# Reordering the opening of a fused attention and expert kernel: constants on ScalarE's queue, weights rounded earlier, tables later, a warm-up of TensorE

## The chip, the cores and the metric

The kernel runs on one core of a Trainium2 chip. The metric is the device time of one launch in microseconds (us). The kernel before takes 1062.06 us (median of 3 runs, 1060.74 to 1066.14).

## What is computed

The input x has 8 batches of 512 x 512. For each batch a matrix is picked from 32 by a token, and multiplied in; an RWKV attention (16 heads of 32, chunks of 128 rows here) follows and is added to x; then a reaction-diffusion stencil, and a mixture of 8 experts whose result is added again.

```
w = weights[subjects];  h = einsum('bct,bcd->bdt', x, w)
xx = shift(h) - h;  xk = h + xx*maa_k  (same for v, r, g)
r, k, v = xr@Wr.T, xk@Wk.T, xv@Wv.T;  g = gelu(xg@Wg.T)
per head and chunk: y = (r@k * Wmat) @ v + r@state * wb;  state = ws*state + k*wk @ v
x = x + (groupnorm(y)*ln_w + ln_b) * g @ Wo.T
du = zX*lap_x(x) + zY*lap_y(x) + zR*x*(1-x)
x = x + gate * (relu(du@W1[e] + b1[e]) @ W2[e] + b2[e])   # one of 8 experts a token, capacity 512
```

Wmat (`decay` here) and the powers of the decays (`kpow`, `rpow`, `wpow`) are tables that the kernel computes once from `time_decay` and `time_faaaa`.

## The kernel before

The program is written out engine by engine, in the order in which each engine works, with semaphores between them. `attention_bodies` runs `body(b)` for b = 0 to 9; body b projects batch b, finishes batch b-1 and makes the stencil and the router of batch b-2. The experts follow behind the bodies.

**Precision.** Large products are made from two float32r halves: `split_product` (L487 to L489) multiplies high by high, high by low and low by high. ScalarE rounds the high half, VectorE subtracts it to get the low half. For weights these are `p_high(p)` (L912) and `p_low(p)` (L1208), for p = 0 to 3 (`PV_`, `PK_`, `PR_`, `PG_`: the weights of v, k, r and g) and p = 4 (Wo, `wo_hi` and `wo_lo`). The weights are loaded to borrowed tiles: v's to `att`, k's to `zt`, r's to `x1h`, g's to `kr`, Wo to `wo_raw`.

**Prologue.** SyncE (SP) issues the loads: x and the picked matrix of batch 0 to `xw`, v's weights, 7 loads of constants that count on `s_cst`, 5 on `s_cst2`, and the other four weight matrices. TensorE makes h of batch 0 with plain float32 matmuls from `xw` (L785, in the four LOW banks) and ScalarE copies it out (`h_evac`, `hs`, L878). ScalarE's program begins with a table load and a wait for all seven constants; then come 24 small exponentials (`rate_h`, `rate_p`, 16 of `decay`, `kpow`, 4 of `rpow`, `wpow`), then `p_high(PV_)`. VectorE clears `hs`, `ones`, `du` and others (`s_init`), waits for `s_cst` and `s_cst2`, takes the mean over each head off v's weights (three instructions, `s_wv`), then `p_low(PV_)`.

**Mixing.** 16 tiles t = 4p + tt are mixed for a batch: ScalarE scales (`h_scaled`, L894), VectorE adds the shifted part (`mixed_tile`, L1195), ScalarE rounds (`mix_high`, L904), VectorE subtracts (`mixed_low`, L1201). The rounded tiles lie in a ring of four, so tile t waits until TensorE has used tile t-4. TensorE takes a tile with 12 matmuls, a projection (`project`) with 48: v to the HIGH banks, then k, r and g, each to the LOW banks, where g waits for r's four copies out (`proj_evac`, L943) and r for k's.

**Body 0** interleaves the remaining weights: `p_high` and `p_low` of r behind tile 5, of g behind tile 7, of Wo behind tile 11. `tables(0)` (16 multiplications of `decay` by the mask, L1176) stands on VectorE between the low halves of tiles 13 and the mixing of tile 14; `tables(1)` (16 additions of the bonus on the diagonal, L1182, and 3 small ones) behind tile 15. Behind g's projection the four chunks are worked off: `scores` (L613), `k_transpose` (L626), a quarter of the next batch's h (`cond_tile`, L496), `state_product` (L635), `from_state` (L658) and `from_scores` (L672); VectorE masks the scores with `decay` (L1351) and makes `kdec`.

**GpSimd** waits for `s_cst2` and the tables' exponentials. In body 0 it issues 10 stores of zeros of 1 MB from `du` (`store_zeros`, which first waits for the loads of batch 1 to `xw`), then multiplies r by the powers of its decay (`r_decay(b, c)`, L1619) for chunks 1, 2 and 3, the third of which waits for `from_state` of chunk 1. VectorE waits for the zeros in body 2 only.

`keep_at_work(n)` (L692) is n idle 128-column float32 matmuls of `ones`; it stands in the later bodies and ahead of the experts.

Of the kernel before, what the change touches and what calls it, by code (L numbers as in the profile page):

```python
# [24 lines left out]
P = 128  # L25
# [14 lines left out]
LAST_ROWS = (3, 2, 0, 1)  # L40
LAST_SUMS = (1, 3, 2, 0)
RING = 4
EXP_LN, GELU = "natural_log_exp_and_others", "gelu_and_others"


# [53 lines left out]
def build(nc, x, subj, zxyr, wcond, maa, wproj, wo, decay_heads, decay_rows, bonus, ln_wb, router_w,  # L99
# [3 lines left out]
    with ctx:  # L103
# [277 lines left out]
        def _(sp):  # L381
# [19 lines left out]

            load_xw(Step(0, 0))
            load_p(PV_)
            sp.dma_start(cst[:], consts[:, 0:CW]).then_inc(s_cst, 16)
            sp.dma_start(table_cst, consts[:, CW:CW + 3 * P]).then_inc(s_cst, 16)
            sp.dma_start(rate_h[:, 1, :], decay_heads.to_broadcast([P, H])).then_inc(s_cst, 16)
            sp.dma_start(rate_p[:, 1, :], decay_rows).then_inc(s_cst, 16)
            sp.dma_start(bonus_sb[:], bonus.to_broadcast([P, H])).then_inc(s_cst, 16)
            sp.dma_start(maa_sb[:], maa).then_inc(s_cst, 16)
            sp.dma_start(zs[:], zxyr.to_broadcast([P, 3, B])).then_inc(s_cst, 16)  # L410
            sp.dma_start(lnwb[:], ln_wb).then_inc(s_cst2, 16)
            sp.dma_start(rw_sb[:], router_w.rearrange("(k p) e -> p k e", p=P)).then_inc(s_cst2, 16)
            sp.dma_start(rb_sb[:], router_b.to_broadcast([P, E])).then_inc(s_cst2, 16)
            sp.dma_start(b1_sb[:], b1).then_inc(s_cst2, 16)
            sp.dma_start(trash[:], consts[:, C_TOK:C_TOK + KT]).then_inc(s_cst2, 16)
            for p in range(1, 5):
                load_p(p)
            sp.wait_ge(s_plo, PR_ + 1)

            def halo_above(b):  # L420
# [63 lines left out]
        def _(pe):  # L484
# [294 lines left out]
                from_scores(b, KT - 1)  # L779


            for r in range(KT):
                pe.wait_ge(s_xw[r], 32)
                for m in range(KT):
                    ins = pe.matmul(LOW[m][:], xw[:, 0, r, m * P:(m + 1) * P], xw[:, 1, r, :], start=r == 0,  # L785
                                    stop=r == KT - 1)
                    if r == KT - 1:
                        ins.then_inc(s_cond, 1)
            pe.wait_ge(s_cst, n_cst)
            pe.wait_ge(s_init, 2)  # L790
            attention_bodies(body)


# [62 lines left out]

        @block.scalar
        def _(act):
            act.preload_act_table_set(EXP_LN)
            act.wait_ge(s_cst, n_cst)  # L860

# [50 lines left out]
                act.activation(p_hi[:, p, :, :] if p < 4 else wo_hi[:], p_raw[p], ACT.Copy).then_inc(s_phi, 1)  # L912

            p_high(PV_)
            for m in range(KT):
                h_evac(Step(0, 0), m, LOW[m])

            act.wait_ge(s_not, 1)
            for t in (0, 2):
# [1 line left out]
                h_scaled(Step(0, 0), t + 1)  # L921
                mix_high(Step(0, 0), t)
                mix_high(Step(0, 0), t + 1)
            p_high(PK_)

            def proj_evac(b, p, banks):
                if p == PG_:
# [58 lines left out]
            def body(b):  # L986
                now, before, last = b.exists(), (b - 1).exists(), (b - 2).exists()
                lap = last and now
                if now:
                    h_scaled(b, 4)  # L990
                    h_scaled(b, 5)
                    mix_high(b, 4)
                if before:
                    deviation(b - 1, KT - 2)
                if now:
                    mix_high(b, 5)
                    if not before:
                        p_high(PR_)
                if lap:
                    lap_factor(b - 2, 0)  # L1000
                if now:
                    h_scaled(b, 6)
                    h_scaled(b, 7)
                if lap:
                    lap_factor(b - 2, 1)
                if before:
                    z_high(b - 1, 0)
                if now:
                    mix_high(b, 6)
                if before:  # L1010
                    deviation(b - 1, KT - 1)
                if now:
                    mix_high(b, 7)
                    proj_evac(b, PV_, HIGH)
                    if not before:
                        p_high(PG_)
                    h_scaled(b, 8)
                    h_scaled(b, 9)
                    mix_high(b, 8)
                    mix_high(b, 9)  # L1020
                if before:
                    z_high(b - 1, 1)
                if is_last(b - 1):
                    du_evac(b - 2)
                if before:
                    z_high(b - 1, 2)
                if now:
                    proj_evac(b, PK_, LOW)
                    h_scaled(b, 10)
                    h_scaled(b, 11)  # L1030
                    mix_high(b, 10)
                    mix_high(b, 11)
                if lap:
                    lap_factor(b - 2, 2)
                if before:
                    z_high(b - 1, 3)
                elif now:
                    p_high(4)
                if now:
                    h_scaled(b, 12)  # L1040
                    h_scaled(b, 13)
                    mix_high(b, 12)
                    mix_high(b, 13)
                if lap:
                    lap_factor(b - 2, 3)
                if now:
                    h_scaled(b, 14)
                    h_scaled(b, 15)
                    mix_high(b, 14)
                    proj_evac(b, PR_, LOW)  # L1050
                    mix_high(b, 15)
                if lap:
                    du_evac(b - 2)
                if now:
                    proj_evac(b, PG_, LOW)
                if lap:
                    router_exp(b - 2)
                if is_last(b - 1):
                    lap_factor(b - 1, 0)
                    router_exp(b - 2)  # L1060
                    for n in range(1, KT):
                        lap_factor(b - 1, n)
                    top_edge(b - 1)
                    w_high(Step(0, 0), 1, 0)
                    w_high(Step(0, 0), 1, 1)
                if is_last(b - 2):
                    du_evac(b - 2)
                    router_exp(b - 2)
                if not now:
                    return  # L1070
                for c in range(KT):
                    if c > 0:
                        squares(b, c - 1)
                    if (b + 1).exists():
                        if c == KT - 1:
                            mix_high(b + 1, 0)
                            mix_high(b + 1, 1)
                        h_evac(b + 1, c, LOW[3])
                        if c == KT - 2:
                            h_scaled(b + 1, 0)  # L1080
                            h_scaled(b + 1, 1)
                        if c == KT - 1:
                            h_scaled(b + 1, 2)
                            h_scaled(b + 1, 3)
                            mix_high(b + 1, 2)
                            mix_high(b + 1, 3)
                    if 0 < c < KT - 1:
                        deviation(b, c - 1)
                    if is_last(b):
                        lap_factor(b - 1, c)  # L1090
                        if c == 2:
                            w_high(Step(0, 0), 0, 0)
                            w_high(Step(0, 0), 0, 1)
                    if c == KT - 1:
                        squares(b, c)
# [62 lines left out]
        def _(dve):  # L1158
# [12 lines left out]
            def tables(part):  # L1171
# [4 lines left out]
                    dve.tensor_tensor(d, d, table_cst[:, C_GT:C_GT + P], ALU.mult).then_inc(s_tab, 1)  # L1176
                if part == 0:
                    return
                for h in range(H):
                    d = decay[:, h % G, h // G, :]  # L1180
                    dve.wait_ge(s_tab, 2 + h + 1)
# [218 lines left out]
            def body(b):  # L1400
# [38 lines left out]
                if before:  # L1439
                    z_low(b - 1, 2)  # L1440
                if now:
                    if not before:
                        p_low(4)
                    mixed_tile(b, 12)
                    mixed_tile(b, 13)
                if before:
# [3 lines left out]
                if now:  # L1450
                    mixed_low(b, 12)
                    mixed_low(b, 13)
                    if not before:
                        tables(0)
                    mixed_tile(b, 14)
                    mixed_tile(b, 15)
                if lap:
# [1 line left out]
                if now:  # L1459
                    mixed_low(b, 14)  # L1460
                    mixed_low(b, 15)
                    if not before:
                        tables(1)
                if before and now:
                    residual(b - 1, range(KT))
                if lap:
# [45 lines left out]
                    if is_last(b):  # L1512
                        laplacian(b - 1, c)

            dve.wait_ge(s_cst2, n_cst2)


            wv = p_raw[PV_].rearrange("p k (h n) -> p k h n", n=N)
            dve.wait_ge(s_wp[PV_], 16)
# [3 lines left out]
            dve.wait_ge(s_wv, 2)  # L1523
            dve.tensor_tensor(wv, wv, vmean.unsqueeze(3).to_broadcast([P, KT, H, N]), ALU.subtract).then_inc(s_wv, 1)
            p_low(PV_)
            for t in (0, 2):
                mixed_tile(Step(0, 0), t)
                mixed_tile(Step(0, 0), t + 1)
                mixed_low(Step(0, 0), t)
                mixed_low(Step(0, 0), t + 1)  # L1530
            p_low(PK_)
            attention_bodies(body)


# [57 lines left out]
        def _(pool):  # L1592
# [48 lines left out]
            def body(b):  # L1641
                now, before, last = b.exists(), (b - 1).exists(), (b - 2).exists()
                lap = last and now
                if now and not before:
                    store_zeros()
                if is_last(b - 1):
                    for n in range(KT):
                        vertical(b - 1, n)
# [7 lines left out]
                if lap:  # L1656
                    scatter(b - 2)
                r_decay(b, 3)

            attention_bodies(body)  # L1660


# [58 lines left out]
```

## Time and profile before

| | |
|---|---|
| median of 3 runs | 1062.06 us (1060.74 to 1066.14) |
| the profiled execution's own time | 1058.86 us |
| its span, first to last instruction | 1057.0 us |
| TensorE busy | 979.8 us (93%) |
| VectorE, ScalarE, GpSimd busy | 721.3, 501.8, 138.0 us |
| mean granted TensorE clock | 0.975 |

The profile is of one execution; 1.9 us of its time lie outside the span. A row of a timeline gives the start and the length of a piece, engine (PE is TensorE's matmuls, PEld its weight loads, DVE VectorE, ACT ScalarE, POOL GpSimd, SPq the sync engine's issuing of transfers), line, operation, output and input, shape, count, and in brackets the idle time ahead of it and what ended it. A float32 matmul is recorded as two instructions. TensorE's matmuls overlap: a 512-column one of the split products has a modelled length of 0.39 us and starts 0.23 us behind the one before.

### The profile page before, as it was taken

To read this page: it belongs to the slowest core of one execution; us is meant where nothing else is said; L and a number is where in the kernel's file an instruction comes from. 1 tells how busy PE (TensorE), PEld (TensorE's weight loads), DVE (VectorE), ACT (ScalarE), POOL (GpSimd) and SP (SyncE) were. 2 spreads that over 40 slices of the span, in tenths; PEclk is the share of its full clock that TensorE was granted. 3 is DMA by queue.
4 is the path that set the end of the run, shared out by engine and by line. 5 is a ranking of instruction groups with operands and counts; after the bars stand their busy time and mean duration, and the time that the engine had idled before them with its cause. 6 is when DMAs were issued, how large, how long until landed. Compare 5 with 4: busy or idle time off the path is not lost.

```text
span 1057.0 us, 18639 instructions
## 1 busy us (share of the span) xinstructions
PE 979.8 (93%) x7432; PEld 746.7 (71%) x7432; DVE 721.3 (68%) x1441; ACT 501.8 (47%) x807; POOL 138.0 (13%) x106
## 2 busy tenths in 40 slices
PE   6879999999999999999999999999988399999994
PEld 2666786678677767766785777677867388878883
DVE  2775763785879488857948794887598656475642
ACT  3753762573376238435733762384344044444430
POOL 0003010000200010011002000100202303242422
PEclk9889999999999999999999999999999699999997
DMA  8008404002400420140024004101612264857643
GB/s 265 32 18 318 186 1 140 2 1 81 140 2 1 146 76 1 45 145 32 1 84 138 1 1 161 61 2 54 222 31 95 102 237 91 249 107 235 151 66 40
DMA packets 38980, 99.36 MB, mean 94 GB/s; under 512 B 5890, under 2 KB 6146, under 8 KB 34802
## 3 DMA queue, kind: packets, MB, share of 16 engines
q1 hardware_dynamic: 30034, 70.82, 19.7%
q0 software_dynamic: 8864, 27.40, 9.9%
q8 instruction: 57, 0.93, 0.4%
q14 instruction: 25, 0.20, 0.1%
HBM read 58.23 MB, written 35.78 MB: 89 GB/s over the span
## 4 chain that ended last, share of the span: by engine, by line
PE 61%; DVE 16%; ACT 8%; DMA 7%; issue 4%; SPq 1%; POOL 1%; ACTq 0%; DVEq 0%; POOLq 0%
PE bank L487 13%; PE bank L489 13%; PE bank L488 13%; PE bank L496 8%; DMA xw<-in_wcond 3%; PE bank L613 2%; PE bank L579 2%; PE bank L672 2%; PE bank L658 2%; ACT mix_hi L904 2%; DVE mixed_even L1195 2%; ACT mixed_even L894 2%; DMA w_raw<-in_w 2%; PE bank L680 1%; PE bank L553 1%
## 5 line engine op out<-in xcount | busy, mean ns | idle before, releaser
L487 PE MATMUL bank<-mix_hi,p_hi 128*128 128x512 f32 x384 | 156.1, 406 | 18.4 <-DVE mix_lo L1201 12.9
L489 PE MATMUL bank<-mix_hi,p_lo 128*128 128x512 f32 x384 | 150.5, 392 | 0.0
L488 PE MATMUL bank<-mix_lo,p_hi 128*128 128x512 f32 x384 | 150.3, 392 | 0.0
L496 PE MATMUL bank<-xw 128*128 128x512 f32 x224 | 104.8, 605 | 4.0 <-DMA xw<-in_wcond 4.0
L1619 POOL TENSOR_TENSOR rdec<-kr,rpow 128x512 f32<-128x512 f32 x24 | 31.2, 1323 | 552.4 <-PE bank L579 467.2
L487 PEld LDWEIGHTS bank<-mix_hi,p_hi 128*128 128x128 f32 x384 | 72.7, 189 | 37.3 <-DVE mix_lo L1201 18.0
L1351 DVE TENSOR_TENSOR att<-bank,decay 128x512 f32<-128x512 f32 x128 | 81.3, 682 | 22.5 <-PE bank L613 18.2
L489 PEld LDWEIGHTS bank<-mix_hi,p_lo 128*128 128x128 f32 x384 | 72.5, 189 | 15.6
L488 PEld LDWEIGHTS bank<-mix_lo,p_hi 128*128 128x128 f32 x384 | 72.7, 189 | 12.8
L1669 POOL DMA_INDIRECT out_rows<-res,tok_i x32 | 60.6, 1894 | 145.1 <-DVE res L1567 137.8
L496 PEld LDWEIGHTS bank<-xw 128*128 128x128 f32 x224 | 39.7, 189 | 50.8 <-issue 41.0
L894 ACT ACTIVATE mixed_even<-hs,maa_not 128x512 f32<-128x512 f32 x64 | 46.0, 719 | 54.7 <-DVE mix_lo L1201 54.6
L904 ACT ACTIVATE mix_hi<-mixed_even 128x512 fp32r<-128x512 f32 x64 | 40.4, 630 | 49.1 <-PE bank L496 24.6
L1195 DVE SCALAR_TENSOR_TENSOR mixed_even<-hs,maa_sb,mixed_even 128x512 f32<-128x512 f32 x64 | 48.0, 750 | 22.6 <-ACT mixed_even L894 22.6
L487 PE MATMUL bank<-p_hi,mix_hi 128*128 128x512 f32 x128 | 54.2, 424 | 6.2 <-DVE mix_lo L1201 6.2
L1379 DVE TENSOR_TENSOR w_lo<-w_raw,w_hi 128x2048 fp32r<-128x2048 f32 x16 | 36.6, 2290 | 28.7 <-ACT w_hi L884 21.3
L980 ACT ACTIVATE rdec<-bank 128x512 f32<-128x512 f32 x24 | 14.3, 598 | 84.8 <-PE bank L553 84.8
L1397 DVE SCALAR_TENSOR_TENSOR zt<-yc,lnwb,zt 128x128 f32<-128x128 f32 x128 | 54.0, 485 | 0.0
L1201 DVE TENSOR_TENSOR mix_lo<-mixed_odd,mix_hi 128x512 fp32r<-128x512 f32 x64 | 44.7, 699 | 11.7 <-ACT mix_hi L904 11.7
L487 PE MATMUL bank<-wo_hi,z_hi 128*128 128x512 f32 x128 | 50.9, 398 | 1.6 <-issue 1.6
L489 PE MATMUL bank<-wo_hi,z_lo 128*128 128x512 f32 x128 | 51.0, 398 | 0.0
L487 PE MATMUL bank<-w_hi,ht_hi 128*128 128x512 f32 x128 | 50.8, 397 | 0.0
(185 smaller groups left out, 2161.4 us busy)
## 6 DMA issues: line engine op xcount, KB each, us to landing
w_raw<-in_w SPq DMA_DIRECT2D x16, 1024.0 KB, 13.3
slots<-du POOLq DMA_DIRECT2D x8, 1032.0 KB
rows_sb<-slots SPq DMA_DIRECT2D x8, 1032.0 KB, 7.6
xw<-in_x SPq DMA_DIRECT2D x32, 256.0 KB, 3.1
xw<-in_wcond SPq DMA_DIRECT2D x32, 256.0 KB, 3.5
x1h<-in_x SPq DMA_DIRECT2D x8, 1024.0 KB, 4.9
out_rows<-x1h SPq DMA_DIRECT2D x8, 1024.0 KB, 6.4
x1h<-x1h SPq DMA_DIRECT2D x16, 224.0 KB, 4.0
```

The source lines that it names most:

```text
L487: pe.matmul(dst, lhs_hi, rhs_hi, start=start, stop=False)
L488: pe.matmul(dst, lhs_hi, rhs_lo, start=False, stop=False)
L489: return pe.matmul(dst, lhs_lo, rhs_hi, start=False, stop=stop)
L496: last = pe.matmul(dst[:], xw[:, 0, r, m * P:(m + 1) * P], xw[:, 1, r, :], start=r == 0, stop=r == KT - 1)
L894: act.activation(mixed[t % 2][:], hs[:, tt, 1:T + 1], ACT.Copy, scale=maa_not[:, p, tt:tt + 1]).then_inc(s_scaled, 1)
L904: act.activation(mix_hi[:, t % RING, :], mixed[t % 2][:], ACT.Copy).then_inc(s_mhi, 1)
L1195: dve.scalar_tensor_tensor(m, hs[:, tt, 0:T], maa_sb[:, p, tt:tt + 1], m, ALU.mult, ALU.add).then_inc(s_mixed, 1)
L1201: dve.tensor_tensor(mix_lo[:, t % RING, :], mixed[t % 2][:], mix_hi[:, t % RING, :].bitcast(F32), ALU.subtract).then_inc(s_mix, 1)
L1351: dve.tensor_tensor(att[:, i, :], HIGH[i][:], decay[:, i, :, :].rearrange("p h q -> p (h q)"), ALU.mult).then_inc(s_mask, 1)
L1379: dve.tensor_tensor(w_lo[:, e, w, :, :], w_raw[:, e, w, :, :], w_hi[:, e, w, :, :].bitcast(F32), ALU.subtract).then_inc(s_wlo, 1)
L1397: dve.scalar_tensor_tensor(z_chunk(zt, c)[:, g], yc[:, c % 2, g * P:(g + 1) * P].rearrange("p (q r) -> p r q", r=KT), lnwb[:, 1, g:g + 1], ...
L1669: pool.indirect_dma_start(out, bass.IndirectOffsetOnAxis(tok_i[:, e, r:r + 1], 0), res[:, e, r, :], None, compute_op=ALU.add).then_inc(s_a ...
```

## The change

The diff moves work in the opening and in body 0, and adds 28 matmuls.

- SP no longer issues the seven `s_cst` loads; ScalarE issues them, in another order, as its first instructions, ahead of its table load. SP issues the other four weight matrices right behind v's, and the five `s_cst2` loads behind those.
- TensorE does 28 matmuls of `ones` by `ones` (128 columns, to the HIGH banks) as soon as `ones` is set, ahead of h of batch 0.
- ScalarE rounds k's weights right behind v's, ahead of the copies of h; VectorE makes their low half right behind v's, ahead of the first mixing.
- VectorE's wait for `s_cst2` moves from the head of its program into `tables(1)`.
- `tables(0)` and the low half of Wo move behind the low half of tile 15: there `tables(0)`, `tables(1)`, `p_low(4)` follow one another. ScalarE rounds Wo behind the high half of tile 15.
- GpSimd stores the zeros behind all three `r_decay` of body 0.

```diff
+WARM_UP = 28
@@ sync
             load_xw(Step(0, 0))
             load_p(PV_)
-            sp.dma_start(cst[:], consts[:, 0:CW]).then_inc(s_cst, 16)
...
-            sp.dma_start(zs[:], zxyr.to_broadcast([P, 3, B])).then_inc(s_cst, 16)
+            for p in range(1, 5):
+                load_p(p)
             sp.dma_start(lnwb[:], ln_wb).then_inc(s_cst2, 16)
...
-            for p in range(1, 5):
-                load_p(p)
             sp.wait_ge(s_plo, PR_ + 1)
@@ tensor
+            pe.wait_ge(s_init, 2)
+            for n in range(WARM_UP):
+                pe.matmul(HIGH[n % 4][:, 0:P], ones[:], ones[:], start=True, stop=True)
+
             for r in range(KT):
                 pe.wait_ge(s_xw[r], 32)
...
             pe.wait_ge(s_cst, n_cst)
-            pe.wait_ge(s_init, 2)
@@ scalar
+            act.dma_start(rate_h[:, 1, :], decay_heads.to_broadcast([P, H])).then_inc(s_cst, 16)
+            act.dma_start(rate_p[:, 1, :], decay_rows).then_inc(s_cst, 16)
+            act.dma_start(table_cst, consts[:, CW:CW + 3 * P]).then_inc(s_cst, 16)
+            act.dma_start(cst[:], consts[:, 0:CW]).then_inc(s_cst, 16)
+            act.dma_start(maa_sb[:], maa).then_inc(s_cst, 16)
+            act.dma_start(bonus_sb[:], bonus.to_broadcast([P, H])).then_inc(s_cst, 16)
+            act.dma_start(zs[:], zxyr.to_broadcast([P, 3, B])).then_inc(s_cst, 16)
             act.preload_act_table_set(EXP_LN)
...
             p_high(PV_)
+            p_high(PK_)
             for m in range(KT):
                 h_evac(Step(0, 0), m, LOW[m])
...
-            p_high(PK_)
@@ scalar, body
                     z_high(b - 1, 3)
-                elif now:
-                    p_high(4)
...
                     mix_high(b, 15)
+                    if not before:
+                        p_high(4)
@@ vector, tables
                 if part == 0:
                     return
+                dve.wait_ge(s_cst2, n_cst2)
@@ vector, body
-                    if not before:
-                        p_low(4)
                     mixed_tile(b, 12)
...
                     mixed_low(b, 13)
-                    if not before:
-                        tables(0)
                     mixed_tile(b, 14)
...
                     mixed_low(b, 15)
                     if not before:
+                        tables(0)
                         tables(1)
+                        p_low(4)
@@ vector
-            dve.wait_ge(s_cst2, n_cst2)
...
             p_low(PV_)
+            p_low(PK_)
...
-            p_low(PK_)
@@ gpsimd, body
-                if now and not before:
-                    store_zeros()
...
                 r_decay(b, 3)
+                if not before:
+                    store_zeros()
```

## Rows read from the trace of the kernel before

**Rows 1.** The page, part 1: busy us, share of the span, instructions.
```profile
PE 979.8 (93%) x7432; PEld 746.7 (71%) x7432; DVE 721.3 (68%) x1441; ACT 501.8 (47%) x807; POOL 138.0 (13%) x106
```

**Rows 2.** Timeline of TensorE's matmuls, 0 to 91 us: start, length, what.
```profile
8.43 16.64 PE L785 MATMUL bank<-xw 128*128 128x512 f32 x32 [8.43 <-DMA xw<-in_wcond]
31.25 0.77 PE L487 MATMUL bank<-p_hi,mix_hi 128*128 128x512 f32 x1 [6.18 <-DVE mix_lo L1201]
...
55.09 0.47 PE L487 MATMUL bank<-mix_hi,p_hi 128*128 128x512 f32 x1 [0.39 <-ACT kr L943]
...
71.34 0.77 PE L487 MATMUL bank<-mix_hi,p_hi 128*128 128x512 f32 x1 [5.11 <-ACT kr L943]
...
84.21 1.17 PE L613 MATMUL bank<-kr 32*128 32x128 f32 x32
...
90.52 0.46 PE L635 MATMUL bank<-v_sb,kdec 128*32 128x32 f32 x32
```

**Rows 3.** Timeline of ScalarE, 17 to 73 us.
```profile
17.67 0.22 ACT L862 ACTIVATE rate_h<-rate_h 128x16 f32<-128x16 f32 x1 [15.63 <-DMA zs<-in_zxyr]
...
24.45 1.89 ACT L912 ACTIVATE p_hi<-att 128x2048 fp32r<-128x2048 f32 x1
26.24 2.01 ACT L878 ACTIVATE hs<-bank 128x512 f32<-128x512 f32 x4
...
39.52 0.63 ACT L904 ACTIVATE mix_hi<-mixed_odd 128x512 fp32r<-128x512 f32 x1
...
70.08 0.63 ACT L904 ACTIVATE mix_hi<-mixed_even 128x512 fp32r<-128x512 f32 x1 [3.23 <-DVE mixed_even L1195]
70.62 2.04 ACT L943 ACTIVATE kr<-bank 128x512 f32<-128x512 f32 x4
```

**Rows 4.** Timeline of VectorE, 19 to 78 us.
```profile
19.02 2.29 DVE L1520 TENSOR_REDUCE sq<-att 128x64 f32<-128x2048 f32 x1 [0.76 <-DMA trash<-in_consts]
...
21.57 2.29 DVE L1524 TENSOR_TENSOR att<-att,sq 128x2048 f32<-128x2048 f32 x1
...
61.03 2.29 DVE L1208 TENSOR_TENSOR wo_lo<-wo_raw,wo_hi 128x2048 fp32r<-128x2048 f32 x1 [1.11 <-ACT wo_hi L912]
...
66.01 3.31 DVE L1176 TENSOR_TENSOR decay<-decay,yc 128x128 f32<-128x128 f32 x16
...
73.82 4.28 DVE L1182 SCALAR_TENSOR_TENSOR decay<-cst,bonus_sb,decay 128x128 f32<-128x128 f32 x16
```

**Rows 5.** Stretches: window, us, busy (count), granted clock, DMA share, GB/s.
```profile
34.78:66.23 31.45, 31.06 (x136) 1.00 0.00 1
...
71.34:75.44 4.10, 4.10 (x10) 0.53 0.00 0
```

**Rows 6.** The sync engine's issuing: start, length, transfer.
```profile
5.97 0.43 SPq L400 DMA_DIRECT2D att<-in_wproj x1
...
164.39 0.33 SPq L395 DMA_DIRECT2D xw<-in_x  x1
```

**Rows 7.** Transfers of the first 60 us: count, size, us to landing.
```profile
att<-in_wproj SPq DMA_DIRECT2D x1, 1024.0 KB, 8.4
```

**Rows 8.** The stretch of the other four weights: us, granted clock, DMA share, GB/s.
```profile
17.60:28.50 10.90, 0.95 1.02 378
```

**Rows 9.** Timeline of TensorE's weight loads in h of batch 0.
```profile
9.44 0.34 PEld L785 LDWEIGHTS bank<-xw 128*128 128x128 f32 x1 [0.52 <-issue]
...
12.86 0.34 PEld L785 LDWEIGHTS bank<-xw 128*128 128x128 f32 x1 [0.52 <-issue]
```

**Rows 10.** Sixteen matmuls of `ones` in the last bodies, at full clock.
```profile
752.49 3.74 PE L692 MATMUL bank<-ones 128*128 128x128 f32 x32
```

**Rows 11.** GpSimd's third decay of r in body 0.
```profile
99.75 1.33 POOL L1619 TENSOR_TENSOR rdec<-kr,rpow 128x512 f32<-128x512 f32 x1 [1.04 <-PE bank L658]
```

**Rows 12.** VectorE's same four instructions, beside GpSimd and without it.
```profile
99.60 2.15 DVE L1392 SCALAR_TENSOR_TENSOR yc<-yc,lnwb,sq 128x128 f32<-128x128 f32 x4 [0.34 <-ACT sq L1109]
...
109.03 1.14 DVE L1392 SCALAR_TENSOR_TENSOR yc<-yc,lnwb,sq 128x128 f32<-128x128 f32 x4 [1.51 <-ACT sq L1109]
```

More of the change, by code:

```diff
@@ L403, in _ @@
             load_p(PV_)
-            sp.dma_start(cst[:], consts[:, 0:CW]).then_inc(s_cst, 16)
[L405 to L409, printed above, removed]
-            sp.dma_start(zs[:], zxyr.to_broadcast([P, 3, B])).then_inc(s_cst, 16)
+            for p in range(1, 5):
+                load_p(p)
             sp.dma_start(lnwb[:], ln_wb).then_inc(s_cst2, 16)
```

## The prediction

> **What bounds the kernel now.** I read the page first: TensorE is busy for 979.8 of 1057.0 us [rows 1], so nothing can be won except where it idles or runs at the lower clock. TensorE's timeline comes next, for the stretch that the diff touches. It has three holes up to 84.21 us: 6.18 us ahead of v's projection, 0.39 us ahead of r's and 5.11 us ahead of g's [rows 2]. Behind 84.21 the diff moves only GpSimd's work. The timelines of ScalarE and VectorE then say what each hole waits for.
>
> The first hole is a chain. The last of the seven constants lands at 17.67 us, the exponentials end at 24.45, v's weights are rounded until 26.24, h is copied out until 28.25 [rows 3], and v's projection begins 3.0 us later [rows 2]. VectorE, which waits for `s_cst2`, works on v's weights only from 19.02 us and is done at 23.86 [rows 4], under the exponentials.
>
> The last hole is `tables(0)`: 3.31 us from 66.01 on VectorE [rows 4], in front of the mixing of tile 14. ScalarE stands in front of tile 14's rounding for 3.23 us, until 70.08, and only behind it copies r's banks out, from 70.62 [rows 3]; g's projection waits for the first of these copies. That idle time also costs clock: of the 4.10 us behind 71.34 the mean granted clock is 0.53, that is 1.2 GHz for nearly all of it [rows 5].
>
> **The terms.** At full clock 136 matmuls took 31.06 us, 0.228 each, so a projection of 48 is 10.96 us [rows 5]. A matmul's modelled end lies 0.16 us behind the next one's earliest start (0.39 against 0.23), so a hole costs 0.16 more than its idle time.
>
> *1. Start of v's projection: earlier by 3.2 us.* v's weights are issued at 5.97 and land 8.4 us later, at 14.4 [rows 6, 7]. They stay behind the same loads as before, so I keep 14.4. VectorE's three instructions took 4.84 us from 19.02 to 23.86 [rows 4]; now they end at 19.2. The exponentials take 6.78 us from the constants' landing (17.67 to 24.45, rows 3) and are hidden if the constants land before 12.4; they are now the first thing that ScalarE issues, with nothing ahead of them on its queue. ScalarE rounds v's weights in 1.8 us, until 21.05, then k's until 22.85. k's land in time: 1 MB takes 2.8 us at 378 GB/s [rows 8], so about 17.2. Four copies of h at 1.9 us end at 24.8, and v's projection would begin 3.0 us later, at 27.8. VectorE makes two low halves of 2.29 us [rows 4] behind 21.1 and is free at 25.7, where the first scaled tile is ready at 25.5: 0.2 us more, so 28.0, against 31.25. Without k's rounding in this place the start would be 1.8 us earlier still; it is paid here to free the next stretch.
>
> *2. The warm-up: worth nothing by itself, but needed.* h of batch 0 took 16.64 us [rows 2]. In it four starts from 9.44 to 12.86 are 0.855 us apart [rows 9], twice what 2.4 GHz gives; 32 at 0.43 would be 13.7 us, so 7 went at half clock, 3.0 us. The 28 matmuls of `ones` are 56 instructions. At full clock 32 take 3.6 us [rows 10], 0.11 each, 0.22 at half. They begin near 1.2 us. If the clock rises after as long as it took here (8.43 to about 13.7), 24 go slowly and 32 fast, and they end near 10.1; if it never rises, at 13.7. So h begins up to 1.7 us behind its data (8.43), and ends near 23.8 instead of 25.07. The fourth copy can begin at 24.3, so this end is hidden by 0.5 us. Without the warm-up, 25.07 would push the start by 0.8 us. Bounds: h ends by 22.2 (no cost) or, with a warm-up at half clock throughout, at 27.4 (costs 3.1).
>
> *3. The hole ahead of r's projection goes: 0.55 us* (0.39 + 0.16). Between v's start and k's copies out, ScalarE and VectorE had to round k's weights one behind the other, 1.9 + 2.3 us. That leaves the loop, but the ring gives back most: tile 5 was rounded at 39.52, 8.27 us behind v's start [rows 3, 2]; now TensorE's second tile must be used first, 24 matmuls with 8 at half clock, 7.1 us behind the start. What follows is unchanged, so it comes 1.2 us earlier against TensorE and the hole closes with 0.6 to spare.
>
> *4. The hole ahead of g's projection goes: 5.27 us* (5.11 + 0.16). With Wo's rounding (1.9 on ScalarE and 2.29 on VectorE) and `tables(0)` out of the way, tile 14's rounding waits only for TensorE to use tile 10, and r's copies follow each bank at once, 0.5 us each against 0.68 us of product a bank.
>
> *5. No half clock in g's projection: 1.9 us.* It took 12.87 us from 71.34 to 84.21 [rows 2] against 10.96.
>
> *6. What is moved must fit under g's projection.* v's start 28.0, k's end 51.4, r's end 62.4, g's end 73.3. Tile 15's low half is done at 64.3. Behind it stand 3.31 + 4.28 + about 0.45 + 2.29 [rows 4]: VectorE is free at 74.6. It is wanted for five operations of about 0.6 us in front of the second `scores`, which follow `state_product`, 6.3 us behind g's end [rows 2]: it may come as late as about 77.0. Covered by 2.4 us; with that cover gone each us late is a us lost. `s_cst2` and Wo land before 35 us and are waited for much later.
>
> *7. GpSimd's order: nothing.* `r_decay` 3 ends at 101.08 [rows 11], so about 90.2 in the new time, which is where the zeros begin to be issued. About 10.5 MB at 378 GB/s is 28 us, until 118. The next loads to `xw` are due at 164.39 [rows 6] less 10.9, at 153.5.
>
> Sum: 3.2 + 0.55 + 5.27 + 1.9 = 10.9 us. Behind 84.21 TensorE works through with holes that hang on other stages' own work, so the shift is carried to the end. The profiled execution took 1058.86 us, so 1048.0. It is 3.2 us below the median of the three runs, but the mean of all four is 1061.95; from 1062 I forecast **1051.0 us**.
>
> A rule speaks against point 6, and a row agrees with it. Four normalizing instructions of VectorE took 2.15 us beside a GpSimd operation of 1.33 us and 1.14 us without one [rows 12]: 1.0 us lost. By the Trainium skill (SBUF — State Buffer, Who interferes with whom) a VectorE instruction with two SBUF inputs and a GpSimd instruction that reads SBUF hold the shared port one at a time. By that rule both early decays of r would stop VectorE outright.
>
> **The rivals.**
> *A, as above:* 1051.0; own range 1048 to 1054. Chance 0.70.
> *B, v's projection starts no earlier.* The 0.4 MB of constants now run beside the loads of `xw` and v's weights; if these land 3 us later, or the warm-up stays slow, the start stays near 31.2. For it: loads can fill the 16 transfer engines, as they do a little later [rows 8]; against: the same bytes had to land by 14.4 before. 1062 - 7.7 = 1054.3. Chance 0.13.
> *C, the hole ahead of g stays*, because r's copies wait for another link of the chain. Terms 4 and 5 are lost: 1062 - 3.75 = 1058.3. Against it: the row names VectorE's mixing, and 3.31 us of tables explain the 3.23 us. Chance 0.06.
> *D, VectorE's tail is late.* Decays 1 and 2 of r now run from about 63 us, beside tile 15 and the tables, and cost VectorE up to 2 x 1.33 = 2.7 us. It is free at 77.3 instead of 74.6, 0.3 behind 77.0; if the low half of Wo suffers too, 1 us. 1051.3 to 1052. Chance 0.08.
> *E, slower: the zeros hold up the loads of batch 2.* Their 28 us begin near 90 and have 35 us to spare. Only if they moved at under 165 GB/s would they reach 153.5, and to end above 1067 they would have to hold the loads 16 us beyond that, at 130 GB/s. Chance 0.03.
>
> **The numbers.** A measurement of this kernel can tell 0.5%, 5.3 us, from no change. A, D and nearly all of B lie beyond that: faster 0.90. C is within: 0.07. E: 0.03. Downwards, term 1 could be 1 us larger, and no half clock ahead of v's first 8 matmuls would give 1.8 more; with the spread of the runs 1047. Upwards B and its spread give 1055.5. This holds A, B and D, 0.9 less their tails.
>
> **What would show it.** In the new profile v's projection starts at 28.0, r's without a hole near 51.4, g's without a hole near 62.4, and `scores` near 73.3; the span is 1046. The first `xw` matmul is at 9 to 10 us and its weight loads are 0.43 us apart from the first. VectorE's low half of Wo ends between 74.6 and 77.3, and the zeros are issued near 90. The forecast is wrong if k's weights land behind 21 us (ScalarE would stand in front of h's copies), if ScalarE needs far over 0.6 us for a transfer's issue, or if r's copies again begin behind the end of r's projection.

## The result and the profile after

The changed kernel takes 1059.02 us (median of 13 runs, 1056.22 to 1061.67) against 1062.23 (13 runs): a ratio of 0.9964, 95% interval 0.9953 to 0.9976. It is faster by 3.2 us, where 11 were forecast. The profiled execution shows nothing of even that: its span is 1057.2 us against 1057.0.

The opening went nearly as forecast. These are TensorE's rows of the changed kernel that answer to [rows 2], up to the `state_product` of chunk 0.

```profile
1.10 8.75 PE L778 MATMUL bank<-ones 128*128 128x128 f32 x56 [1.10 <-DVE base L1165]
10.29 14.00 PE L783 MATMUL bank<-xw 128*128 128x512 f32 x32 [0.43 <-DMA xw<-in_wcond]
29.93 0.76 PE L481 MATMUL bank<-p_hi,mix_hi 128*128 128x512 f32 x1 [5.64 <-DVE mix_lo L1206]
...
75.16 1.17 PE L607 MATMUL bank<-kr 32*128 32x128 f32 x32
...
81.45 0.46 PE L629 MATMUL bank<-v_sb,kdec 128*32 128x32 f32 x32
```

Between 29.93 and 75.16 no row has an idle time: the holes ahead of r's and g's projections are gone, and `scores` begins 9.05 us earlier than at 84.21. ScalarE and VectorE show the two ends of that stretch.

```profile
21.23 1.91 ACT L916 ACTIVATE p_hi<-att 128x2048 fp32r<-128x2048 f32 x1 [2.91 <-DVE att L1525]
23.05 1.89 ACT L916 ACTIVATE p_hi<-zt 128x2048 fp32r<-128x2048 f32 x1
24.85 2.04 ACT L882 ACTIVATE hs<-bank 128x512 f32<-128x512 f32 x4
...
62.35 2.64 ACT L947 ACTIVATE kr<-bank 128x512 f32<-128x512 f32 x4
```
```profile
16.35 2.29 DVE L1521 TENSOR_REDUCE sq<-att 128x64 f32<-128x2048 f32 x1 [4.32 <-DMA att<-in_wproj]
...
65.54 1.48 DVE L1206 TENSOR_TENSOR mix_lo<-mixed_odd,mix_hi 128x512 fp32r<-128x512 f32 x1 [2.51 <-ACT mix_hi L908]
66.93 4.41 DVE L1180 TENSOR_TENSOR decay<-decay,yc 128x128 f32<-128x128 f32 x16
71.27 4.28 DVE L1187 SCALAR_TENSOR_TENSOR decay<-cst,bonus_sb,decay 128x128 f32<-128x128 f32 x16
...
75.82 2.28 DVE L1213 TENSOR_TENSOR wo_lo<-wo_raw,wo_hi 128x2048 fp32r<-128x2048 f32 x1
78.02 0.69 DVE L1356 TENSOR_TENSOR att<-bank,decay 128x512 f32<-128x512 f32 x1
```

Most of the gain is given back 26 us later. TensorE, changed kernel, 101 to 113 us, where L652 is `from_state` of chunk 3:

```profile
101.12 0.95 PE L652 MATMUL bank<-rdec,state 32*32 32x128 f32 x25
105.34 0.65 PE L652 MATMUL bank<-rdec,state 32*32 32x128 f32 x7 [3.27 <-issue]
105.91 6.52 PE L490 MATMUL bank<-xw 128*128 128x512 f32 x8
112.28 1.02 PE L674 MATMUL bank<-sq,cst 128*128 128x512 f32 x2
```

The same groups before, up to the long one:

```profile
110.20 1.07 PE L658 MATMUL bank<-rdec,state 32*32 32x128 f32 x32
111.20 3.70 PE L496 MATMUL bank<-xw 128*128 128x512 f32 x8
```

TensorE stops behind 25 of the 32 matmuls of one group, where no instruction waits for anything ("issue"), for 3.27 us. The clock falls, and the eight long matmuls behind it take 6.52 us instead of 3.70: 3.27 and 2.82 are 6.1 us. With the slower last seven and the broken overlap of the matmuls the next group begins 6.6 us later than in run a1 below, which has no stop (112.28 against 105.65). A row of body 2 tells the balance, before and after: the first tile there that comes late.

```profile
222.77 0.50 PE L487 MATMUL bank<-mix_hi,p_hi 128*128 128x512 f32 x1 [0.57 <-DVE mix_lo L1201]
```
```profile
219.99 0.50 PE L481 MATMUL bank<-mix_hi,p_hi 128*128 128x512 f32 x1 [0.65 <-DVE mix_lo L1206]
```

2.8 us are left of 9.05, which fits the 3.2 us of the timed runs. The single profiled execution loses them again, most of it ahead of the experts: at their first product the lead is 0.4 us (849.96 against 850.37), at the end nothing.

GpSimd tells what moved meanwhile: the zeros are issued from 91.94 to 97.9, and fill the transfer engines until about 120.

```profile
90.67 1.33 POOL L1620 TENSOR_TENSOR rdec<-kr,rpow 128x512 f32<-128x512 f32 x1 [22.50 <-PE bank L652]
91.94 4.49 POOL L1628 DMA_DIRECT2D slots<-du x8
96.42 1.52 POOL L1631 DMA_DIRECT2D out_rows<-du x2
```

### The profile page after: what moved, and what is told of

Read it like the earlier page. It is cut to its first block, busy times and chain, and to the rows that moved or that the text cites. A ratio compares the mean times of both kernels' runs of the same rounds, so it can differ in the third digit from the quotient of the medians.

```text
span 1057.2 us, 18750 instructions
## 1 busy us (share of the span) xinstructions
PE 987.6 (93%) x7488; PEld 754.7 (71%) x7488; DVE 721.6 (68%) x1441; ACT 502.7 (48%) x807; POOL 138.9 (13%) x106
## 4 chain that ended last, share of the span: by engine, by line
PE 61%; DVE 16%; DMA 10%; ACT 6%; issue 4%; SPq 1%; POOL 1%; ACTq 0%; DVEq 0%; POOLq 0%
PE bank L481 13%; PE bank L483 13%; PE bank L482 13%; PE bank L490 8%; DMA w_raw<-in_w 3%; DMA xw<-in_wcond 3%; DMA b_sb<-in_b 3%; PE bank L573 2%; PE bank L607 2%; PE bank L666 2%; PE bank L652 2%; ACT mix_hi L908 2%; ACT mixed_even L898 1%; DVE mixed_even L1200 1%; PE bank L674 1%
## 5 line engine op out<-in xcount | busy, mean ns | idle before, releaser
L490 PE MATMUL bank<-xw 128*128 128x512 f32 x224 | 107.6, 619 | 4.6 <-DMA xw<-in_wcond 4.6
L984 ACT ACTIVATE rdec<-bank 128x512 f32<-128x512 f32 x24 | 14.4, 599 | 84.7 <-PE bank L547 84.7
L1206 DVE TENSOR_TENSOR mix_lo<-mixed_even,mix_hi 128x512 fp32r<-128x512 f32 x64 | 44.1, 689 | 11.8 <-ACT mix_hi L908 9.1
```

The source lines that it names most:

```text
L490: last = pe.matmul(dst[:], xw[:, 0, r, m * P:(m + 1) * P], xw[:, 1, r, :], start=r == 0, stop=r == KT - 1)
L1206: dve.tensor_tensor(mix_lo[:, t % RING, :], mixed[t % 2][:], mix_hi[:, t % RING, :].bitcast(F32), ALU.subtract).then_inc(s_mix, 1)
```

## The experiments

**Theory I.** TensorE stops because its next instructions have not been fetched. The page of the profile lists, among the transfer queues, the engines' own instructions (queue, kind: packets, MB, share), the same in both kernels:

```profile
q8 instruction: 57, 0.93, 0.4%
```

That is 16 KB a packet. The Trainium skill (Advanced Engine Details and Errata, ISA Cache) gives a cache line as 16 KB or 256 instructions, so a packet would hold 128 matmuls with their weight loads. By that figure the 7432 matmuls and 7432 weight loads [rows 1] are 58 packets, an estimate, and 57 were moved. Counted so, the 128th matmul back from the stop lies in `state_product` at 97.9 us. If the next block is asked for when one begins, it was asked for there; in the chunks' small matmuls a block lasts only about 4 us, and the zeros held the transfer engines. Warm-up and zeros together make this: 28 float32 matmuls are 56 recorded ones, and move every block's border 56 matmuls back in the program.

**Rival II:** the stop is a wait that the profile doesn't show, for `rdec` above all. **Rival III:** moving the zeros costs by itself.

**a1, the zeros behind batch 0** (in `body` of GpSimd):
```diff
                 if not before:
+                    pool.wait_ge(s_pv, 16)
                     store_zeros()
```


> The changed kernel, but GpSimd waits for the last chunk of batch 0 (s_pv at 16) before it issues the zeros, so that they move under the projections of batch 1. Theory I (TensorE's instructions are fetched by the same transfer engines; in the chunks, where 128 small matmuls last 4 us, the fetch that is asked for at about 98 us waits behind the zeros): the stop of 3.27 us inside from_state of chunk 3 disappears, and with it the 2.8 us of half clock behind it; v's projection of batch 1 begins some 9 us ahead of the kernel before, and the time is about 6 us below the changed kernel, 1053. Rival II (the stop has nothing to do with the zeros, it is a wait for rdec, or the instructions come late anyway): the stop stays, time 1059.

1054.83 us, ratio 0.9924 (0.9909 to 0.9940). TensorE's group is whole, and the first late tile of body 2 comes at 213.40, 9.4 us ahead of the kernel before:

```profile
101.11 1.08 PE L652 MATMUL bank<-rdec,state 32*32 32x128 f32 x32
...
105.65 1.02 PE L674 MATMUL bank<-sq,cst 128*128 128x512 f32 x2
...
213.40 0.50 PE L481 MATMUL bank<-mix_hi,p_hi 128*128 128x512 f32 x1 [0.63 <-DVE mix_lo L1206]
```

TensorE is at the same instruction at the same time in a1 and in the changed kernel (`scores` of chunk 3 at 99.00 in both), so the transfers can be compared directly. The instruction packet in the stretch 98 to 99 us of a1, and in 103 to 104 us of the changed kernel, which has none from 98 to 103:

```profile
q8 instruction: 1, 0.02, 6.3%
```
```profile
q0 software_dynamic: 56, 0.40, 97.4%
q8 instruction: 1, 0.02, 5.5%
```

They start at 98.5 and 103.1. The zeros (queue q0) held the fetch back by 4.5 us, and TensorE went on 2.3 us behind its start. By the same 2.3 us, a1's block was there at 100.8, 1.3 us before it was needed at 102.1; 4.5 us later makes a stop of 3.3 us, and 3.27 were measured. The next packet in a1 starts at 102.4, again just behind a border counted by 128 matmuls.

By the Trainium skill (DMA: Bandwidth & Descriptors, Queues, rings and completion order) a transfer engine takes turns between its queues and drains a whole packet, typically 9 to 17 descriptors, before it switches. The zeros' queue moved 56 of what the profile counts as packets in this 1 us on 16 engines, 0.29 us each; if each of these is one descriptor, a turn is 2.6 to 4.9 us, an estimate, and one turn would account for the 4.5 us. No run shows how many make a turn.

The kernel before had a late fetch too. With 56 matmuls fewer ahead, its block begins in `scores` at 108.6, and the packet starts at 112.5, under its own zeros, 3.9 us behind the block's begin where a1's came 0.7 us behind. But that block holds eight long matmuls and reaches into v's projection, to 118.4 us, so nothing stopped.

**a2, the zeros back at the head** of GpSimd's `body`, the rest as changed:
```diff
+                if now and not before:
+                    store_zeros()
...
                 r_decay(b, 3)
-                if not before:
-                    store_zeros()
```


> The changed kernel with store_zeros back at the head of GpSimd's body 0. Theory I: the zeros then move from about 81 to 109 us and still cover the fetch asked for at 98; a stop of 1 to 4 us stays at the same instruction (behind 25 of 32 matmuls of from_state of chunk 3) and the time is that of the changed kernel, 1057 to 1060. Theory III (it is the move of the zeros alone that costs): no stop, 1053.

1058.50 us, ratio 0.9962 (0.9949 to 0.9975), as the changed kernel. The stop stays where it was:

```profile
101.48 0.95 PE L652 MATMUL bank<-rdec,state 32*32 32x128 f32 x25
105.11 0.42 PE L652 MATMUL bank<-rdec,state 32*32 32x128 f32 x7 [2.68 <-issue]
```

Undoing the zeros' move doesn't help. Rival III falls, and b2 below agrees.

**a3, 30 matmuls of warm-up:**
```diff
-WARM_UP = 28
+WARM_UP = 30
```


> The changed kernel with 30 warm-up matmuls instead of 28: four more recorded matmuls with their weight loads ahead of everything. Theory I (a block of a fixed number of instructions runs out): the stop moves four matmuls earlier, behind 21 of the 32 of from_state of chunk 3 instead of 25. Rival II (a wait or the operand rdec): it stays behind 25, or goes to the head of the group.

The stop moved by exactly four matmuls (one run, 1059.51 us):

```profile
102.03 0.84 PE L652 MATMUL bank<-rdec,state 32*32 32x128 f32 x21
106.44 0.68 PE L652 MATMUL bank<-rdec,state 32*32 32x128 f32 x11 [3.56 <-issue]
```

No wait and no operand does that. Rival II falls.

**a4, the warm-up alone, added to the kernel before:**
```diff
+            pe.wait_ge(s_init, 2)
+            for n in range(WARM_UP):
+                pe.matmul(HIGH[n % 4][:, 0:P], ones[:], ones[:], start=True, stop=True)
```


> The kernel before with the warm-up of 28 matmuls alone. Theory I: its instruction stream is now shifted as in the changed kernel, and its zeros move from 90 to 118 us, so the same instruction, near 111 us here, is fetched under them: a stop of about 3 us and half clock behind it, some 5 to 6 us slower than before (1067), while v's projection starts no earlier, since it waits for ScalarE. Rival II and III: no stop, 1062 or up to 1 us less.

1067.18 us, ratio 1.0040 (1.0023 to 1.0056). The stop is there, at the same instruction:

```profile
111.25 0.95 PE L659 MATMUL bank<-rdec,state 32*32 32x128 f32 x25
115.08 0.65 PE L659 MATMUL bank<-rdec,state 32*32 32x128 f32 x7 [2.88 <-issue]
```

**c4, the same with the zeros behind batch 0** (a4 and a1's edit):

> The kernel before with the warm-up of 28 matmuls, and the zeros behind the last chunk of batch 0. With the warm-up alone it took 1067.2. Theory I: without zeros in the way of the fetch the stop goes: 1062 or up to 1 us less. If the warm-up costs by itself: 1067.

1062.64 us, ratio 1.0009 (0.9996 to 1.0023), and no stop. a4 and c4 bound it: the warm-up by itself costs nothing that these runs can tell (c4's interval allows 2.4 us), and 4.5 us where a fetch meets the zeros.

**b1, 20 matmuls of warm-up,** zeros as the change has them:
```diff
-WARM_UP = 28
+WARM_UP = 20
```


> The changed kernel with 20 warm-up matmuls instead of 28, zeros where the change has them. Theory I: 16 recorded matmuls fewer, so the block whose fetch waits behind the zeros ends 16 matmuls later: 7 of from_state, the 8 long ones of the next batch's h, and 1 behind. These 8 last 3.4 us longer than small ones would, until about 106 us, and the fetch lands at about 105.3: no stop or under 0.5 us, clock kept, time about 1053 to 1055. A rival by which the 28 matmuls or the zeros in themselves cost would give 1059.

1053.71 us, ratio 0.9917 (0.9900 to 0.9933). One number, eight fewer idle matmuls, is worth 5.3 us: no stop. TensorE idles 4.07 us ahead of v's projection, not 5.46 as in a1, and the first matmul there is modelled at 0.47 us, where a1's took 0.77 at half clock. That is no gain: the clock falls at 31.35 us, and up to 34.77 the matmuls start 0.43 us apart all the same.

```profile
10.33 15.70 PE L783 MATMUL bank<-xw 128*128 128x512 f32 x32 [3.11 <-DMA xw<-in_wcond]
30.10 0.47 PE L481 MATMUL bank<-p_hi,mix_hi 128*128 128x512 f32 x1 [4.07 <-DVE mix_lo L1206]
```

**b2, the zeros moved in the kernel before,** nothing else (the change's edit of GpSimd alone):

> The kernel before with the zeros moved behind r_decay 3, alone. Theory I: its blocks end 56 matmuls further on than in the changed kernel, in stretches with long matmuls, so the zeros, now from 101 to 129 us, hit no fetch that is short of time: same time as before, 1062, no stop. Theory III (the later zeros are what costs): a stop of some 3 us and 1065 to 1068.

1061.95 us, ratio 1.0001 (0.9987 to 1.0014). The move is harmless where no short block lies under it.

**b3, a1 without the warm-up:**
```diff
-WARM_UP = 28
+WARM_UP = 0
```


> The changed kernel with the zeros behind the last chunk of batch 0 and without the warm-up. h of batch 0 begins at 10.4 with its data and runs its first 7 or so at half clock, so it ends near 27.0 instead of 24.4; the last copy of h then ends near 27.5 instead of 26.9, and v's projection begins 0.7 to 1 us later: 1055.5. If the warm-up is worth its 3 us of half clock it is 1058; if nothing, 1054.8.

1053.16 us, ratio 0.9914 (0.9895 to 0.9933): the median is 1.7 us under a1's, where I had expected 0.7 over it, but the intervals overlap widely. h of batch 0 ends at 26.37, 2.0 us later, while v's projection begins at 29.99 against 29.84, since ScalarE and v's weights set it. TensorE idles only 3.62 us ahead of it, and its first six matmuls there run at full clock; then the clock falls, and eight run at half.

```profile
10.49 15.88 PE L783 MATMUL bank<-xw 128*128 128x512 f32 x32 [10.49 <-DMA xw<-in_wcond]
29.99 0.47 PE L481 MATMUL bank<-p_hi,mix_hi 128*128 128x512 f32 x1 [3.62 <-DVE mix_lo L1206]
...
31.91 0.63 PE L482 MATMUL bank<-p_lo,mix_hi 128*128 128x512 f32 x1
```

The stretch of these eight (window, us, busy and count, granted clock, DMA share, GB/s):

```profile
31.48:34.47 2.99, 2.99 (x8) 0.50 0.00 0
```

So the later clock drop costs what the earlier one does: `scores` begins at 75.33 us against 75.12 in a1, and the late tile of body 2 stands at 213.44 against 213.40. The trace gives the warm-up a worth of 0.0 to 0.2 us; the 1.7 us by which the median lies lower are not explained by it.

**b4 and c1, why v's weights are late.** They were issued at 6.17 and landed 10.2 us later, against 8.4 [rows 7]. b4 holds five constants back until they have landed, c1 the four other weight matrices (on a1):
```diff
+            act.wait_ge(s_wp[PV_], 16)
             act.dma_start(table_cst, consts[:, CW:CW + 3 * P]).then_inc(s_cst, 16)
```
```diff
             load_p(PV_)
+            sp.wait_ge(s_wp[PV_], 16)
             for p in range(1, 5):
```


> The changed kernel, but ScalarE waits for v's weights before it issues the last five constants, the two of 0.2 MB among them. It tells why v's weights landed 10.2 us behind their issue instead of 8.4. If the constants on the second queue take the bandwidth from them: first data of h back near 8.4 to 9.3 us and v's weights landed 8.4 to 9 us behind the issue. If it is the four weight loads issued behind them: still 10. The total is of no interest, the exponentials come late.

> The changed kernel with the zeros behind the last chunk of batch 0, and SyncE waits until v's weights have landed before it issues the other four. If the loads queued behind v's weights are what keeps them (they landed 10.2 us behind their issue, 8.4 before): they land 8.5 to 9.5 behind it, near 15, v's projection begins near 28.5 instead of 29.8, the idle time ahead of it is about 4 us and the clock stays at 2.4 GHz as it did in the run with 20 warm-up matmuls: 1.3 + 1.7 us, 1052. If it is the constants on the other queue: no change, 1054.8.

The median times to landing (count, size, us), changed kernel, b4, c1:

```profile
xw<-in_wcond SPq DMA_DIRECT2D x4, 256.0 KB, 6.4
att<-in_wproj SPq DMA_DIRECT2D x1, 1024.0 KB, 10.2
```
```profile
xw<-in_wcond SPq DMA_DIRECT2D x4, 256.0 KB, 4.3
att<-in_wproj SPq DMA_DIRECT2D x1, 1024.0 KB, 9.5
```
```profile
xw<-in_wcond SPq DMA_DIRECT2D x4, 256.0 KB, 6.5
att<-in_wproj SPq DMA_DIRECT2D x1, 1024.0 KB, 9.1
```

Both hold them back, by one profile each: the constants on the second queue are all of the delay of `xw` (5.0 in the kernel before) and 0.7 us of v's weights', the loads queued behind are 1.1. b4 takes 1066.91 us (one run), since its exponentials come late. c1 takes 1052.06 us, ratio 0.9907 (0.9892 to 0.9922), with v's projection at 28.96. Its time came as expected, but 1.7 us of the expected gain were a clock that would stay at 2.4 GHz; it fell, after 4.57 us of idling. In body 2 c1 leads a1 by 1.1 us (212.28 against 213.40), so the agreement of the time is in part luck.

**c2, tables and Wo back in their old places** (on a1; the edit of the tables is shown, Wo's two halves move likewise):
```diff
+                    if not before:
+                        tables(0)
                     mixed_tile(b, 14)
```


> The changed kernel with the zeros behind the last chunk of batch 0, and tables(0) and Wo's two halves back where they stood before. Terms 4 and 5 of the prediction: a hole of about 5 us ahead of g's projection and half clock behind it, 7 us more than with the tables behind tile 15: 1061.5. If the ring and r's copies hide the tables: 1055.

1061.19 us, ratio 0.9995 (0.9984 to 1.0005), 6.4 us above a1; by the two ratios, each against the kernel before in the same session, 7.5. The hole is back, with half clock behind it:

```profile
69.75 0.77 PE L481 MATMUL bank<-mix_hi,p_hi 128*128 128x512 f32 x1 [4.70 <-ACT kr L947]
```

**c3, k's rounding back behind the first mixing** (on a1):
```diff
             p_high(PV_)
-            p_high(PK_)
...
                 mix_high(Step(0, 0), t + 1)
+            p_high(PK_)
```


> The changed kernel with the zeros behind the last chunk of batch 0, and the rounding of k's weights back behind the first mixing on both engines. By term 1 v's projection begins 1.8 us earlier, near 28, when the copies of h follow v's weights at once; then the idle time ahead of it is 3.6 us and the clock stays, 1.7 us more; by term 3 a hole of 0.5 to 1 us comes back ahead of r's projection. 1052. If k's early rounding were needed for the rest, 1055 to 1057.

1051.69 us, ratio 0.9902 (0.9887 to 0.9917): the fastest median, 3.1 us under a1, but its interval overlaps those of c1, b1 and b3, and by a little a1's too. v's projection begins at 28.16 instead of 29.84, and a hole comes back ahead of r's, smaller than the start's gain. The clock ahead of v's projection fell all the same, after 3.83 us of idling, against my expectation. In body 2 c3 leads a1 by 0.85 us (212.55 against 213.40).

```profile
28.16 0.76 PE L481 MATMUL bank<-p_hi,mix_hi 128*128 128x512 f32 x1 [3.83 <-DVE mix_lo L1206]
...
52.01 0.47 PE L481 MATMUL bank<-mix_hi,p_hi 128*128 128x512 f32 x1 [0.35 <-ACT kr L947]
```

## Why the prediction was wrong

**The step that failed is the sentence behind the sum:** "Behind 84.21 TensorE works through with holes that hang on other stages' own work, so the shift is carried to the end". With it fell the parts of terms 2 and 7 that priced the warm-up at its own duration and the zeros by the data loads they might meet. I looked for what the zeros could delay among the program's transfers and found 35 us to spare. The transfer that they delayed is in no line of the kernel. Its queue stood on the profile's page of the kernel before, with 0.4% of the span; its cost was 6.6 us. a1, a3, a4 and c4 show the cause, and b1 removes it without touching the zeros. The Trainium skill (Advanced Engine Details and Errata, ISA Cache) gives the size of the block, 256 instructions, and the traces agree: counted by 128 matmuls with their weight loads, two blocks of a1 begin near 97.9 and 102 us, and its packets start at 98.5 and 102.4. Weighed against rows for the chunks, that figure could have led to the rival that was missing.

Of the 11 us that were forecast, 1.9 are lost in term 1 and 6.6 at the stop, by the traces. Without the stop, a1 takes 1054.83 us, 4.2 below the changed kernel and 3.8 above the forecast.

**Term 1, start of v's projection, was 3.2 us and measured 1.3.** I kept v's weights' landing at 14.4; they landed at 16.35. Rival B's "the same bytes had to land by 14.4 before" was wrong in two ways: the constants, now on their own queue, took their share ahead of `xw` and v's weights (b4), and so did the four matrices now issued right behind (c1). From the landing on, the chain was right: 13.6 us to v's projection, forecast and measured. Of the 3 us by which rival B had the data late, 2 came true.

**Term 2** had h at 23.8 and was 24.29, all at full clock. But "Without the warm-up, 25.07 would push the start by 0.8 us" failed: without it h ends at 26.37, and b3 measures 0.15 later. ScalarE works on v's and k's weights until 24.8 either way, and its four copies of h then end 0.2 us later without the warm-up. So it buys next to nothing here, and it moved the block's border under the zeros.

**Terms 3, 4 and 5 held.** No holes; from v's start to `scores` 45.2 us (forecast 45.3, before 53.0). c2 prices 4 and 5 at 6.4 us, or 7.5 by the ratios (forecast 7.2). c3 returns a hole of 0.35 us for term 3 (forecast 0.55 with its drain), and measures the price of it, forecast as 1.8 us at the start, as 1.7, which is more than the hole is worth: by the traces that part of the change loses 0.85 us, which the timed runs can hardly tell.

**Term 6 held, with rival D's mechanism in it.** Beside GpSimd's decays 1 and 2, from 65.17 to 68.17 us, the low half of tile 15 took 1.48 us and `tables(0)` 4.41, where such a half takes 0.69 alone and the tables took 3.31 [rows 4]: 1.9 of the 2.7 us that rival D allowed. VectorE was free 2.9 us behind the start of `scores`, where I had 1.3 and room for 3.7. The second `scores` did not wait.

**What stays open.** Of the 9.4 us that a1 leads in body 2, its profile has 8.5 left at the experts' first product (841.83 against 850.37) and 6.9 at the end; the timed runs show 7.4. Single profiles of the fourteen kernels differ by 2.0 us from that product to the end (206.3 to 208.3). There a1's TensorE waits 1.9 us for the experts' loads where it waited 0.7 before; no run here isolates that. Nor is it shown why b3's median lies 1.7 us under a1's.

## What to carry to other kernels

Code is a transfer too. Where an unrolled program runs many short instructions, look up which bulk transfer covers that stretch, and expect that adding or removing any instruction ahead shifts which of them it hits: an idle time with no releaser inside a group, that moves when the count of instructions ahead changes, is its mark. Put bulk stores under stretches of long instructions. And price a warm-up by what waits for the stretch that it speeds up: here h of batch 0 ended 2.0 us earlier with it and v's projection began 0.15 us earlier.

## What the runs showed of the hardware

- A fetch of TensorE's instructions takes a packet of 16 KB; it began at 98.5 us with free transfer engines and 103.1 us under 10 MB of stores, and TensorE went on 2.3 us behind its start (2.7 to 3.6 us of idling in five profiles, always behind 25 matmuls of the group, or 21 with four more ahead).
- After 3.83, 4.57 and 5.46 us of idling v's projection began at 1.2 GHz. After 3.62 and 4.07 us it began at 2.4 GHz, and the clock fell 1.4 and 1.3 us later, for 3.4 us: a short idle time put the loss off and didn't avoid it.
- Loads queued behind another on the same queue slow it: v's weights landed after 10.2 us with four behind it, 9.1 without (one profile each).
